# The tails of the last four batches: other passes, halves of columns, and orders of their own

## What was changed

Pass 15 does the tails of batches 12 and 13, pass 16 that of batch 14, and pass 17 that of batch 15, in two halves of two row blocks each (`tail_c`, `tail_d`: 128x256 instead of 128x512, and 128x8 instead of 128x16). Passes 15, 16 and 17 have their own tables of slots and banks. In pass 16 the gate and the mix of batch 15 run in two parts, heads 0 to 2 and then head 3, and the final tail reads `mixed` directly, not through the ring. The tail's products run on VectorE in pass 17 alone. The second tail's tiles lie in the space of the preparation, which has no more use in pass 15; the ring of mixes has 2 places instead of 4.

```diff
-X2_RING, MIX_RING = 8, 4
+X2_RING, MIX_RING = 8, 2
...
+NEAR_VECTOR_AT = {
...
+    "xs": (1, 0), "nzf": (1, 8), "y2": (2, 2), "mean2": (2, 2), "xc2": (2, 3), "var2": (2, 4), "xs2": (2, 11),
+    "head": (3, 9), "head2": (3, 13), "out": (3, 15), "y_b": (0, 9), "xc_b": (0, 11), "var_b": (0, 11),
+    "xs_b": (1, 6), "nzf_b": (1, 14), "y2_b": (2, 4), "mean2_b": (2, 6), "xc2_b": (2, 7), "var2_b": (2, 7),
+    "xs2_b": (2, 12), "head_b": (3, 11), "head2_b": (3, 13), "out_b": (3, 15),
+}
...
+END_CHUNK_SLOT = [0, 0, 0, 1, 3, 4, 10, 11, 12, 12, 13]
+
+END_AV_SLOT = [11, 13, 15, 15]
+
+END_VECTOR_AT = {
+    "gate_a": (2, 0), "gate2_a": (2, 1), "gate_b": (2, 15), "gate2_b": (3, 0), "y_b": (0, 7), "xc_b": (0, 7),
+    "var_b": (0, 13), "xs_b": (1, 2), "nzf_b": (1, 10), "y2_b": (2, 1), "mean2_b": (2, 4), "xc2_b": (2, 6),
+    "var2_b": (2, 7), "xs2_b": (2, 10), "head_b": (3, 7), "head2_b": (3, 13), "out_b": (3, 15),
+}
...
+LAST_PARTS = (range(0, 3), range(3, 4))
...
+STEADY = Order(USES, CHUNK_SLOT, AV_SLOT, ADD_SLOT, VECTOR_AT, SCALAR_AT, POOL_AT)
+NEAR = Order(NEAR_USES, CHUNK_SLOT, AV_SLOT, ADD_SLOT, NEAR_VECTOR_AT, NEAR_SCALAR_AT, NEAR_POOL_AT)
+ENDING = Order(END_USES, END_CHUNK_SLOT, END_AV_SLOT, END_ADD_SLOT, END_VECTOR_AT, END_SCALAR_AT, END_POOL_AT)
+FINAL = Order(FIN_USES, [], [], 0, FIN_VECTOR_AT, FIN_SCALAR_AT, FIN_POOL_AT)
...
-        self.tail = TAIL_LAG <= v < B + TAIL_LAG
+        self.tail = TAIL_LAG <= v < B
+        self.near = v == B - 1
...
-        self.pair = v == B + 1
-        self.uses = [(n, k) for n, k, _, _ in USES if self.has(n, k)]
+        self.last = v == B
+        self.final = v == B + 1
+        self.order = FINAL if self.final else ENDING if self.ending else NEAR if self.near else STEADY
...
-def tails(ph, v, a, b):
-
-    return ([(a, v - TAIL_LAG)] if ph.tail else []) + ([(b, v - TAIL_LAG + 1)] if ph.pair else [])
+def tails(ph, v, a, b, c, d):
+
+    if ph.final:
+        return [(c, v - 2), (d, v - 2)]
+    return ([(a, v - TAIL_LAG)] if ph.tail else []) + ([(b, v - 2)] if ph.near or ph.last else [])
...
+        tail_b = Tail("b", B - 3, sem, placed_in(free_early), squares[:, 1], second=True)
+        tail_c = Tail("c", B - 1, sem, placed_in(free_late), squares[:, 2, 0:G16 // 2 * (D + 1)], c0=0, chunks=C // 2)
+        tail_d = Tail("d", B - 1, sem, placed_in(free_late), squares[:, 2, G16 // 2 * (D + 1):], second=True, c0=C // 2, chunks=C // 2)
...
-                    if k == 3 and ph.prev:
+                    if k == 3 and ph.prev and not ph.ending:
                         ready(x_pool.sem, x_pool.after(v - 1, "mixed3"))
                         keep(mixring, v - 1, mixed[:].rearrange("p c n d -> p (c n d)"), mix_kept)
...
+        def on_pool(ph, t):
+
+            return not ph.final
...
+                def mix_last(b, at):
+
+                    for part, heads in enumerate(LAST_PARTS):
+                        if at == ph.order.vector["gate_" + "ab"[part]]:
+                            if part == 0:
+                                dve.wait_ge(x_pool.sem, x_pool.after(b - 1, "mixed3"))
+                            gate(x_last, part, heads, 1 + part)
+                        if at == ph.order.vector["gate2_" + "ab"[part]]:
+                            weigh(x_last, part, heads, x_act.after(b + part, "lex"))
+                            for n in heads:
+                                mix_head(dve, b, n, x_last, part)
...
                     def products(*steps):
-                        for name in steps if ph.ending else ():
+                        for name in () if on_pool(ph, t) else steps:
                             product(dve, ph, v, t, b, name)
 
-                    if at == VECTOR_AT["y"]:
-                        dve.wait_ge(mix_kept, (b + 1) * 16)
-                        step("y", nc.vector.tensor_tensor(t.y.rearrange("p g d -> p (g d)"), slot(mixring),
-                                                          resid[:].rearrange("p c n d -> p (c n d)"), ALU.add))
+                    if at == ph.order.vector[t.use("y")]:
+                        if ph.final:
+                            dve.wait_ge(x_pool.sem, x_pool.after(b, "mixed3"))
+                            values = mixed[:].rearrange("p c n d -> p (c n d)")
+                        else:
+                            dve.wait_ge(mix_kept, (b + 1) * 16)
+                            values = slot(mixring)
+                        step("y", nc.vector.tensor_tensor(t.y.rearrange("p g d -> p (g d)"), values[:, t.cols],
+                                                          resid[:].rearrange("p c n d -> p (c n d)")[:, t.cols], ALU.add))
```

More of the change, by code:

```diff
@@ new lines, with __init__ @@
+FIN_SCALAR_AT = {
+    "sq": (0, 1), "sq2": (1, 15), "fex": (3, 7), "sq_b": (1, 0), "sq2_b": (3, 4), "fex_b": (3, 15),
+}
+FIN_POOL_AT = {
+    "trs": (0, 1), "g": (0, 11), "fx": (2, 3), "h1m": (2, 4), "trs2": (2, 6), "g2": (3, 1), "fo": (3, 1),
+    "fmul": (3, 14), "trs_b": (0, 9), "g_b": (1, 4), "fx_b": (1, 4), "h1m_b": (2, 5), "trs2_b": (2, 10),
+    "g2_b": (3, 1), "fo_b": (3, 4), "fmul_b": (3, 14),
+}
+END_ADD_SLOT = 13
+LAST_PARTS = (range(0, 3), range(3, 4))
+class Order:
+    def __init__(self, uses, chunk, av, add, vector, scalar, pool):
+        self.uses, self.chunk, self.av, self.add = uses, chunk, av, add
+        self.vector, self.scalar, self.pool = vector, scalar, pool
+        self.bank = {(name, k): bank for name, k, _, bank in uses}
@@ L132, in has @@
         if name in ("fxT", "h1T", "h2", "foT", "fg"):
-            return self.tail
+            return self.tail or self.final
         if name in ("fxT_b", "h1T_b", "h2_b", "foT_b", "fg_b"):
-            return self.pair
+            return self.near or self.ending
         return {"q": self.query(k), "mT": self.block(k, 1), "nat0": self.block(k, 3), "nat1": self.block(k, 3),
@@ L180, in iteration_start @@
     for q in PHASES:
-        mine = len([u for u in q.uses if BANK[u] == bank])
+        mine = len([u for u in q.uses if q.bank[u] == bank])
         if q is ph:
@@ L650, in body @@
                         for n in range(NH):
-                            if ph.prev and at == POOL_AT[f"mix{n}"] and not ph.ending:
-                                mix_head(pool, v - 1, n)
-                        for t, b in tails(ph, v, tail_a, tail_b):
+                            if ph.prev and not ph.ending and at == ph.order.pool[f"mix{n}"]:
+                                mix_head(pool, v - 1, n, x_dve, v - 1)
+                        for t, b in tails(ph, v, *all_tails):
                             tail(ph, v, t, b, at)
             def tail(ph, v, t, b, at):
-                if at == POOL_AT["trs"]:
+                if at == ph.order.pool[t.use("trs")]:
                     pool.wait_ge(t.dve.sem, t.dve.after(b, "vs"))
                     power(t.pool, t.rs, t.vs)
-                if at == POOL_AT["trs2"]:
+                if at == ph.order.pool[t.use("trs2")]:
                     pool.wait_ge(t.dve.sem, t.dve.after(b, "vs2"))
@@ L663, in tail @@
                 for step in ("g", "fx", "h1m", "g2", "fo", "fmul"):
-                    if at == POOL_AT[step] and not ph.ending:
+                    if at == ph.order.pool[t.use(step)] and on_pool(ph, t):
                         product(pool, ph, v, t, b, step)
@@ L731, in transposes @@
                 def transposes(dst, src, full):
-                    for c in range(C):
+                    for c in range(src.shape[1]):
                         mm = nc.tensor.transpose(dst[:, c * P:c * P + P], src[:, c, :], ident[:])
@@ L736, in side @@
                 def side(k, s):
-                    for name, uk, us, _ in USES:
+                    for name, uk, us, _ in ph.order.uses:
                         if (uk, us) != (k, s) or not ph.has(name, k):
@@ L848, in tail_use @@
                         dst, full = shared(t.use(name), k)
-                        for c in range(C):
+                        for c in range(t.chunks):
                             mm = nc.tensor.matmul(dst[:, c * P:c * P + P], t.h1m[:, c * P:c * P + P], fc2_s[:],
@@ L855, in tail_use @@
                         dst, full = shared(t.use(name), k)
-                        transposes(dst, t.fo.rearrange("p (c n) d -> p c (n d)", c=C), full)
+                        transposes(dst, t.fo.rearrange("p (c n) d -> p c (n d)", n=NH), full)
                     elif name == "fg":
-                        done(t.use("foT"), 3)
+                        done(t.use("foT"), ph.at[t.use("foT")])
                         dst, full = shared(t.use(name), k)
-                        for c in range(C):
+                        for c in range(t.chunks):
                             mm = nc.tensor.matmul(dst[:, c * FGW:c * FGW + FGW], t.foT[:, c * P:c * P + P], fgT_s[:],
@@ L875, in body @@
                                     maxima(v, k, pos)
-                        for t, at in enumerate(AV_SLOT):
+                        for t, at in enumerate(ph.order.av):
```

(71 more changed lines are left out.)

234 lines of the change are left out of this document (125 added, 109 removed), and 17 rows, old and new, of tables (END_USES, NEAR_POOL_AT, NEAR_USES, NEAR_VECTOR_AT).

## What the kernel has to compute

```python
x = x + gnn(layernorm(x), adj)
sx = einsum("bsh,ndh->bnsd", layernorm(x), hl_w) + hl_b
q, k, v = ...                                   # 4 heads, 4 experts each, d = 32
att = softmax(einsum("bnesd,bntd->bnest", q, k) * d ** 0.5 + causal)
out = where(pad, 0, einsum("bnest,bntd->bnesd", att, v))
gs = softmax(einsum("bnsf,nef->bnse", out, gate_w) + gate_b)
mixed = einsum("bnsed,bnse->bnsd", out, gs)      # the mix
# the tail
fx = layernorm(mixed + resid, ln_g, ln_b)
pm = fx == 0
hx = relu(where(pm, 0, fx @ fc1_w.T + fc1_b))
hx = where(pm, 0, hx @ fc2_w.T + fc2_b)
fo = layernorm(hx + fx, fnorm_g, fnorm_b)
fg = softmax(fo @ fgate_w.T)                     # over the four heads
x = x + fo * fg
```

## Where the time went without the edit

| | us |
|---|---|
| median of 3 runs | 1240.39 (1237.93 to 1240.71) |
| profiled execution, its own time | 1237.9 |
| span of the profiled execution | 1236.0 |
| TensorE busy (matmuls) | 1112.2 (90%) |
| VectorE busy | 899.8 (73%) |
| ScalarE busy | 672.0 (54%) |
| GpSimd busy | 608.5 (49%) |
| last maximum on VectorE ends | 1129.0 |
| VectorE ends its last step | 1233.2 |

### Profiler output for the unedited kernel

The page is one execution under the profiler, slowest core; times in us unless marked ns, Lnnn a source line. Parts: engine busy times, 40 slices in busy tenths (PEclk is TensorE's granted clock), DMA queues, the critical chain, the costliest instruction groups (busy, mean ns, idle before and its releaser), DMA issues. The chain is left out here.

```text
span 1236.0 us, 30632 instructions
## 1 busy us (share of the span) xinstructions
PE 1112.2 (90%) x9518; PEld 648.5 (52%) x9584; DVE 899.8 (73%) x2013; ACT 672.0 (54%) x1458; POOL 608.5 (49%) x541
## 2 busy tenths in 40 slices
PE   3689999999999999999999999999999999998722
PEld 2346465555656555555655555565655555554312
DVE  3466666777778778777778877777877878777575
ACT  2345665655656565655656665565656565554411
POOL 2012252556574555556554555657455555647411
PEclk9789999999999999999999999999999999999955
DMA  3252433332413433342332423341343332220000
GB/s 110 81 137 72 114 83 106 81 108 78 115 47 82 116 85 95 85 109 65 95 86 79 113 78 106 77 115 46 82 116 85 95 86 68 80 76 23 1 17 17
DMA packets 81894, 102.37 MB, mean 83 GB/s; under 512 B 11700, under 2 KB 61364, under 8 KB 81844
## 3 DMA queue, kind: packets, MB, share of 16 engines
q1 hardware_dynamic: 81844, 101.72, 30.1%
HBM read 63.41 MB, written 23.07 MB: 70 GB/s over the span
## 5 line engine op out<-in xcount | busy, mean ns | idle before, releaser
L1059 DVE TENSOR_REDUCE mx<-MX 128x1 f32<-128x384 f32 (+3 forms) x704 | 425.8, 636 | 78.9 <-PE MX L700 62.4
L904 ACT ACTIVATE PT<-ST 128x512 f32<-128x512 f32 (+1 forms) x704 | 361.9, 558 | 121.4 <-PE ST L714 120.0
L567 POOL TENSOR_TENSOR psum<-PT 128x768 f32<-128x768 f32 x128 | 232.9, 1841 | 54.6 <-ACT PT L904 44.2
L696 PE MATMUL MX<-KT,QT 96*128 96x384 f16 (+3 forms) x1024 | 237.5, 302 | 11.2 <-DVE mx L1059 6.5
L711 PE MATMUL ST<-QT,KT 98*128 98x512 f16 (+1 forms) x704 | 237.5, 363 | 3.6 <-ACT PT L904 1.1
L629 POOL TENSOR_TENSOR trs<-tvs,mhalf 128x16 f32<-128x16 f32 x30 | 87.1, 2905 | 280.5 <-DVE tvs L1203 280.5
L726 PE MATMUL O<-PT,V 128*32 128x512 f32 (+3 forms) x2048 | 177.8, 442 | 0.9 <-ACT PT L904 0.9
L700 PE MATMUL MX<-maskneg,identb 128*128 128x128 bf16 x702 | 171.7, 245 | 0.0
L696 PEld LDWEIGHTS MX<-KT,QT 96*128 96x128 f16 x1024 | 89.7, 98 | 124.6 <-DVE mx L1059 38.1
L714 PE MATMUL ST<-masknegT,identb 128*128 128x128 bf16 (+1 forms) x640 | 147.6, 231 | 0.0
L711 PEld LDWEIGHTS ST<-QT,KT 98*128 98x128 f16 x704 | 68.7, 98 | 80.8 <-issue 28.6
(11 more groups left out here) (181 smaller groups left out, 1686.3 us busy)
## 6 DMA issues: line engine op xcount, KB each, us to landing
QT<-q_scratch SPq DMA_DIRECT2D x128, 256.0 KB, 4.1
adj_i<-adj SPq DMA_DIRECT2D x16, 1024.0 KB, 7.4
q_scratch<-qhi SPq DMA_DIRECT2D x64, 128.0 KB
q_scratch<-qlo SPq DMA_DIRECT2D x64, 128.0 KB
mrep<-nonzero_scratch SPq DMA_DIRECT2D x64, 128.0 KB
xin<-x SPq DMA_DIRECT2D x16, 256.0 KB, 4.4
x2ring<-x SPq DMA_DIRECT2D x16, 256.0 KB, 4.5
KT<-khi SPq DMA_DIRECT2D x128, 32.0 KB, 3.3
```

The source lines that it names most:

```text
L567: pool.tensor_tensor(psum[:, e0:e0 + ne], first, second, ALU.add).then_inc(added, 1)
L696: nc.tensor.matmul(MX[:, mx_bank(n, pos), i * w:i * w + w], QT[0:96, n, e0 + i, P * c:P * c + P], KT[0:96, n, 0:w], start=(i == 0), stop=F ...
L904: nc.scalar.activation(PT[:, n % 2, a:a + ne * w], ST[:, (11 * n + c) % 2, 0:ne * w], ACT.Exp, scale=SCALE).then_inc(exp_done, 1)
L1059: nc.vector.tensor_reduce(mx[:, n % 2, e0:e0 + ne, c], tile, AX.X, ALU.max).then_inc(mx_free, 1)
```

## Timing with the edit

New time over old: 0.9931, so faster.

The changed kernel took 1231.51 us (1230.51 to 1233.22, 5 runs) against 1240.39 us: a ratio of 0.9931, with a 95% interval of 0.9920 to 0.9943. It is faster by 8.9 us, where 27 were forecast. The profiled execution took 1231.14 us with a span of 1229.1, so the spans of the two kernels (1236.0 and 1229.1) differ by 6.9.

What follows compares the result with a forecast made beforehand. TensorE was taken to bound the pass with the last maxima, and a chain of dependent small steps, mostly VectorE's, the end behind it; 1240.4 - 21 - 9 - 3 + 6 = 1213 us, range 1202 to 1225.

Steps and rivals of the forecast that it cites:

- The final pass, forecast 21 us off: Final pass: two halves of one tail replace two whole tails (45.9 us); vector steps, power steps and the rest save 21 us.
- 11 us of vector steps: Final pass: about 20 full-width steps per tail; two tails cost 27.6 us, two halves 16.8, so 11 less.
- 5 of GpSimd's power steps: Final pass: the four power steps fall from 2.905 to an estimated 1.65 us, 5 us less.
- 5 of transposes, matmuls and copies: Final pass: transposes, matmuls and copies halve too, saving about 5 us.
- The middle pass, forecast 12 us off: Middle pass: 9 us saved on batch 15's mix and 3 by the new order of batch 14's tail.
- should hide under the attention: Middle pass: batch 14's tail, its products now on GpSimd, should be covered by the attention work.
- 9 us to the mix: Middle pass: gate to tail takes 13.4 us; with one head left, an estimated 4, so 9 off.
- 3 to the tail's new order: Middle pass: the new order of batch 14's tail may give 3 us back.
- The estimate of 4 us for the last head by itself: Middle pass: only one head's mix is left behind the last block, taking an estimated 4 us.
- The pass with the last maxima, forecast 6 us more: Batch 13's tail joins a pass where TensorE is full; its matmuls, transposes and some in-order stalls cost about 6 us.
- The way to a slower kernel: Full pass: GpSimd collisions stretch 28 vector steps by 1.6 us, 45 us in all, giving 1252 us; slower had chance 0.03.

## Review

### Why the forecast of 1213 us was too low

The change made the kernel 8.9 us faster (1240.39 to 1231.51), not 27, and the time lies outside the range of 1202 to 1225. Three passes are changed: the one with the last maxima of the scores, the middle pass behind it, and the final pass with the tail of batch 15. In the two traces the account is: final pass -17.0 us, middle pass -0.5, the pass with the last maxima +12.0, and 1.0 by which that pass began earlier; the medians differ 2 us more than the traces' spans. Against the forecast the three passes miss 4, 11.5 and 6 us. **The main cause of the gain is the shorter final pass, 28.9 instead of 45.9 us, and the main cause of its smallness is that the other tails were not hidden: batch 13's, with the new slots made for it, cost 12.0 us where it was put, and batch 14's keeps the middle pass at 48.7 us, after 49.2 before.** Both are shown by leaving them out: instead of 1231.5 us the kernel took 1216.8 without batch 14's tail, and 1219.5 without batch 13's tail and the slots made for it. That batch 13's tail had held the middle pass before the change is read from the trace alone; no run left it out there.

*The final pass, forecast 21 us off, measured 17.0.* The forecast added 11 us of vector steps, 5 of GpSimd's power steps, and 5 of transposes, matmuls and copies. The mechanism, half the width and half the tails, was right. The 128x256 vector steps took 0.42 to 0.43 us, and VectorE's work fell by the 11 us of the forecast (29.5 to 18.7). The half-width power step took 1.64 us against an estimate of 1.65. What failed is adding 10 us of power steps, matmuls and copies on top as if each of them lay on the path: VectorE's idle time fell only from 16.4 to 10.2 us, by 6.2. With batch 15's tail whole instead of in halves the kernel took 1237.9 us and the pass 34.2 us, so 11.7 us came from having one tail there instead of two, and 5.3 from the halves.

The Trainium skill, in "VectorE: DVE Perf Modes", section "The TRN2 errata — SBUF-src ops pay a fixed extra latency per instruction", gives (N+151)/0.96 ns for an fp32 addition of two tensors, which makes 691 and an estimated 424 ns for 512 and 256 elements; the trace agrees, with 0.69 and 0.42 us. Half the width is 0.61 of the time, which is why two halves of one tail need more vector time than one whole: 18.7 us against 14.8 in the final pass.

*The middle pass, forecast 12 us off, measured 0.5.* This is the step that failed most. The forecast read the 13.4 us from the gate to the next tail's first step as the price of mixing four heads plus a rest, and said that batch 14's tail "should hide under the attention". It gave 9 us to the mix, with only one head left behind the last block, and 3 to the tail's new order. It had not looked at how long a tail in that pass takes. Batch 13's had run from 1139.82 to 1187.27, through the whole pass, and batch 14's now runs from 1153.16 to 1197.88: one whole tail replaced another. With batch 14's tail left out (1216.8 us), attention and mix took 33.3 us from the last maximum to the final pass. The only whole tail that ran alone, batch 15's in the final pass, took 34.2 us. Side by side they took 48.7, so 15 us of the tail came on top.

All of these 15 us lie behind the gate of heads 0 to 2, which came at the same time with the tail and without it (1171.44 and 1171.46); the final pass followed 26.5 us later with it and 11.2 without. The rows show how the tail holds the attention up, since each engine works its list in order. TensorE waited 2.12 us for a GpSimd product of the tail, with the last head's matmuls behind that. ScalarE stood 6.21 us before the tail's squares, with the copy of the last head's row sums right behind them. VectorE stood 3.10 us before a step that waited for GpSimd's power, with the last head's gate behind it. From the finished mix the final pass had to wait another 4.07 us, behind the output of batch 14. TensorE's granted clock between the two gates, a mean of 0.73 instead of 1.00, makes an estimated 1.0 us of the 15. How much each of these places cost by itself was not tried.

The new slots did bring the first gate nearer, 22.2 us behind the last maximum instead of 35.8, but it is the gate of three heads only, and what was gained ahead of it was lost behind it. The estimate of 4 us for the last head by itself was right: from its gate to the final pass it took 3.8 us without batch 14's tail. With the tail it took 9.6, and the split of the mix did not pay, since the tail ended after the last head did.

*The pass with the last maxima, forecast 6 us more, measured 12.0.* The forecast took TensorE to be full in that pass, busy for 37.22 of 38 us. That holds only up to 1110, where the stretch that it had read ends; of the 28.1 us behind, TensorE was busy for 23.6. The 6 us were to cover the second tail's matmuls and transposes and some stalls; TensorE's own work alone grew by 6.1 us, and its idle time, for which nothing was left, by another 6.0. Leaving out the second tail brought the kernel to 1227.6 us, 3.9 less, and the pass 5.9 us down in the trace; putting the old slots back as well brought the kernel to 1219.5 and the pass to 57.0 us again, its length before the change. So the cost is of both the work and the new orders, 12 us together; the split is not settled, since with the tail out and the new slots in, TensorE had the lower clock for a while, an estimated 3.2 us of the pass. Which of the new slots cost time was not looked into.

*The way to a slower kernel* was the collision of VectorE with GpSimd, 45 us if 28 steps stretched by 1.6. Little of it came. Single steps were stretched, one full-width step to 1.90 us, but VectorE's busy time in the pass with the last maxima grew by 12.0 us, and at unstretched lengths the second tail's own steps (twelve at 0.69, one at 0.42 and 1.2 us of small ones) account for 9.9 of that. So about 2 us are left for stretching, not 45.

### What to carry to other kernels

Before a chain of dependent steps is moved beside other work, measure both alone and look whether such a chain filled the place already. Similar lengths are not enough: here some 34 us of tail beside 33 of attention and mix took 48.7. Engines that work their lists in order pass on a tail's waits to whatever stands behind it in any of the lists, so a step of the critical work should stand ahead of a step that waits for another engine, though no run here tried such an order. When a chain is cut into halves, count the saved work on the busiest engine and its waits apart: here the work fell as counted, and only part of the waits did.

### What the runs showed of the hardware

A small VectorE step beside a running GpSimd product took several times its time: the 128x64 product at 1188.33, with GpSimd's full-width product at work from 1188.15 to 1189.41, took 1.16 us, and the step at 1189.78 beside the next one 1.00 us. With these products on VectorE the same two steps took 0.27 and 0.18 us. The Trainium skill, "SBUF — State Buffer", section "Who interferes with whom", says that a vector instruction with two inputs in SBUF contends with a GpSimd instruction that reads SBUF; these rows agree: both stretched steps ended within 0.1 us of the GpSimd step beside them (1189.49 and 1189.41, 1190.78 and 1190.75).

GpSimd's power step goes with its width: 1.02 us for 128x4, 1.64 for 128x8, 2.93 for 128x16.

TensorE's granted clock fell in a pass that was dense with work: with batch 13's tail left out it stood at 1.00 from 1080 to 1124 us, at a mean of 0.76, 0.50 and 0.89 in the next three stretches of 4 us, and at 1.00 again. Ahead of the fall TensorE was busy for 3.79 of 4 us and then waited 2.10 us for a maximum on VectorE. In the changed kernel, a wait of 1.98 us in the same pass left the clock at 1.00 throughout. The two levels are 1.2 and 2.4 GHz; why one wait lowered it and the other did not is not shown.
